# Attention over heads with another order of projections, maxima and final products, and token attention with another order of its score products

**Trace summary.** How to read it: one execution, slowest core, us unless ns; L and a number is a source line. 1 busy time by engine, 2 the same in 40 slices (tenths; PEclk the granted TensorE clock), 3 DMA queues, 4 the chain that set the end, 5 groups by cost and what they waited for, 6 DMA issues and landing times. The chain is left out here.

```text
span 1343.1 us, 17473 instructions
## 1 busy us (share of the span) xinstructions
PE 1206.5 (90%) x5812; PEld 863.3 (64%) x5812; DVE 907.5 (68%) x1580; ACT 418.9 (31%) x1120; POOL 492.9 (37%) x477
## 2 busy tenths in 40 slices
PE   6889598899999999999999999768999699788776
PEld 5766454677777777777777777546888455345433
DVE  5597855777767777676767777546455589576775
ACT  4432111133323223323323233344321344204443
POOL 4382244544344443444343442112112034443431
PEclk9979899999999999999999999879999899897888
DMA  6000330110101111110101000042000300000001
GB/s 229 1 1 1 112 132 27 44 32 25 40 25 32 30 31 31 31 31 23 39 23 39 23 16 1 1 153 100 0 1 1 121 1 1 0 1 1 0 1 63
DMA packets 22553, 49.24 MB, mean 37 GB/s; under 512 B 4257, under 2 KB 5282, under 8 KB 20962
## 3 DMA queue, kind: packets, MB, share of 16 engines
q1 hardware_dynamic: 22498, 48.53, 11.0%
HBM read 46.42 MB, written 2.10 MB: 36 GB/s over the span
## 5 line engine op out<-in xcount | busy, mean ns | idle before, releaser
L868 POOL TENSOR_TENSOR a_qT<-a_turned 128x512 f32<-128x512 f32 x64 | 81.4, 1273 | 271.6 <-DVE a_turned L1088 271.6
L1027 ACT ACTIVATE a_prob<-ps,a_bias 128x128 f32<-128x128 f32 x256 | 90.5, 366 | 174.5 <-DVE a_bias L1117 174.5
L44 PE MATMUL ps<-a_xT,a_wq 128*128 128x512 f32 x288 | 125.8, 437 | 0.2 <-DVE a_xT L56 0.2
L44 PE MATMUL ps<-a_wo,a_oT 128*128 (+1 forms) x256 | 112.5, 440 | 10.7 <-DVE a_oT L56 10.7
L1110 DVE COPY_PREDICATED ps<-a_hidden,a_fill 128x512 f32<-128x512 int32 x64 | 71.7, 1120 | 65.9 <-issue 65.3
L46 PE MATMUL ps<-a_xT,a_wq 128*128 128x512 f32 x288 | 115.0, 399 | 0.0
L45 PE MATMUL ps<-a_xT,a_wq 128*128 128x512 f32 x288 | 114.7, 398 | 0.0
L46 PE MATMUL ps<-a_wo,a_oT 128*128 (+1 forms) x256 | 102.3, 400 | 0.0
L45 PE MATMUL ps<-a_wo,a_oT 128*128 (+1 forms) x256 | 101.3, 396 | 0.0
L968 PEld LDWEIGHTS ps<-a_kT,a_qT 128*128 128x128 f32 x512 | 66.3, 192 | 41.3 <-issue 38.6
L127 POOL TENSOR_SCALAR varpe<-meanvar 128x1 f32<-128x1 f32 x64 | 21.0, 329 | 191.1 <-DVE meanvar L122 191.1
(11 more groups left out here) (317 smaller groups left out, 2918.3 us busy)
## 6 DMA issues: line engine op xcount, KB each, us to landing
a_piece<-in_a_wq SPq DMA_DIRECT2D x32, 256.0 KB, 2.6
a_piece<-in_a_wo SPq DMA_DIRECT2D x32, 256.0 KB, 3.0
f_whole<-in_f_w SPq DMA_DIRECT2D x6, 1024.0 KB, 6.1
ctxT<-in_ctxT SPq DMA_DIRECT2D x4, 1024.0 KB, 8.0
x<-in_x SPq DMA_DIRECT2D x8, 256.0 KB, 8.7
f_w<-in_f_w SPq DMA_DIRECT2D x2, 1024.0 KB, 7.2
a_wk<-in_a_wk SPq DMA_DIRECT2D x8, 256.0 KB, 2.7
a_wv<-in_a_wv SPq DMA_DIRECT2D x1, 2048.0 KB, 13.3
```

What stands on the lines that cost most here:

```text
L44: nc.tensor.matmul(out, weights[HI], moving[HI], start=first, stop=False)
L868: nc.gpsimd.tensor_tensor(dst, turned[:, slot, 0, :], turned[:, slot, 1, :], ALU.add)\
L1027: nc.scalar.activation(prob[:, slot, h, :], ps[:, S_BANK, h * P:(h + 1) * P], ACT.Exp, bias=bias[:, slot, h:h + 1], scale=scale, accum_out ...
```

**Old kernel.**

| Of the kernel before | |
|---|---|
| median of 3 runs | 1342.5 us (1342.42 to 1348.09) |
| the profiled execution, its own time | 1345.19 us |
| span of its trace | 1343.1 us |
| busy: TensorE, VectorE, ScalarE, GpSimd | 1206.5, 907.5, 418.9, 492.9 us |
| granted TensorE clock, mean | 0.952 of full speed |
| first layer: first maximum, first final product, last addition to `x` (VectorE) | 53.13, 119.82, 157.41 us from the start |
| token attention: first maximum, last addition to `x` (VectorE) | 1218.14, 1318.12 us |
| L1096, another addition of 128x512 from PSUM to `x` on VectorE, mean | 688 ns |

**Task.**

```python
def _L0_xattn_ref(q, v, k, Wq, bq, Wk, bk, Wv, bv, head_num):
    ...
    scores = jnp.einsum('bqd,bkd->bqk', Q, K) / jnp.sqrt(jnp.asarray(hd, jnp.float32))
    attn = jax.nn.softmax(scores, axis=0)          # Q, K, V: (8 * 16, 128, 32)
    res = jnp.einsum('bqk,bkd->bqd', attn, V)
    ...
def _L3_xattn_ref(query, key, value, Wq, bq, Wk, bk, Wv, bv, proj_k, proj_v, Wm, bm):
    ...
    k = jnp.einsum('bdn,nk->bdk', k, proj_k)
    v = jnp.einsum('bdn,nk->bdk', v, proj_v)
    ...
    scores = jnp.einsum('bdhn,bdhk->bhnk', q, k) / HD ** 0.5
    prob = jax.nn.softmax(scores, axis=-1)
    x = jnp.einsum('bhnk,bdhk->bdhn', prob, v)
    return _conv1x1(x.reshape(b, HD * H, -1), Wm, bm)
...
x = x + _L0_xattn_ref(_layernorm(x, axis=-1), ctx_4096, ctx_4096, ...)
...
x = x + _L2_ffn_ref(_layernorm(x, axis=-1), L2_ffn_weight, ...)
x = x + _L3_xattn_ref(_layernorm(x, axis=-1), ctx_4096, ctx_4096, ...)
```

**Change tried.** In the first layer, `Wk` and the first half of the context arrive in two parts, and the first two key projections run in two parts, too. Before the loop stand only the keys and queries of the first half; the other eight units follow in pairs behind the scores of batches 0 to 3. The split of `Wv` moves behind the copies of batch 2, the running maximum is one reduction over three lines, of which ScalarE copies one, and the exponential of a step is taken one batch later. The last total is added on TensorE; the factors are multiplied by the inverse all at once, and each batch by its factor in one instruction; the addition to `x` runs through it in another order. Keys and values of the first two batches of token attention are made in the linear layer ahead, and in its loop the next scores go ahead of the query and the output.

```diff
...
-            k.load(sp, "a0_w0", whole[:, 0, :, :], w["Wk"])
-            k.load(sp, "ctxT0", k.ctxT[:, :, 0:HALF], ctxT_dram[0])
+            for n, pair in enumerate(PAIRS):
+                k.load(sp, f"a0_w0_{n}", whole[:, 0, pair, :], w["Wk"][:, pair, :])
+                k.load(sp, f"ctxT0_{n}", k.ctxT[:, pair, 0:HALF], ctxT_dram[0][:, pair, :])
...
+            k.load(sp, "a0_w1", whole[:, 1, :, :], w["Wq"])
             k.load(sp, "ctxT1", k.ctxT[:, :, HALF:TOK], ctxT_dram[1])
-            k.load(sp, "a0_w1", whole[:, 1, :, :], w["Wq"])
...
-            sp.wait_ge(S["wk_low"], 1)
+            sp.wait_ge(S["pair_low"], 4)
             k.load(sp, "a0_w2", whole[:, 0, :, :], w["Wv"])
...
                 k.row_rstd(pool, link, 0, b)
-                if 2 <= b < 2 + C:
-                    pool.wait_ge(S["w_high"], WQ + 1)
-                    w_low(nc.gpsimd, S["wq_low"], wq_parts, 1, b - 2)
-            pool.wait_ge(S["w_high"], WV + 1)
+                if b == 1:
+                    pool.wait_ge(S["w_high"], 1)
+                for c in ({1: (0,), 2: (1,), 3: (2, 3)}.get(b, ())):
+                    w_low(nc.gpsimd, S["wq_low"], wq_parts, 1, c)
+            pool.wait_ge(S["w_high"], 2)
             for c in range(C):
                 w_low(nc.gpsimd, S["wv_low"], wkv_parts, 0, c)
...
-            for b in SUM_ON_PE[:1]:
-                difference(b)
-                pool.wait_ge(S["part_ready"], 1)
-                running_total(b, part[:, 0, :])
-            difference(NB - 1)
+                    running_total(b, part[:, 1, :])
+            difference(NB - 2)
+            pool.wait_ge(S["max_ready"], NB)
             nc.gpsimd.tensor_tensor(factor[:, :, :], runmax[:, :, :],
                                     runmax[:, NB - 1, :].unsqueeze(1).to_broadcast([P, NB, P]), ALU.subtract)\
               .then_inc(S["spread_ready"], 1)
-            pool.wait_ge(S["part_ready"], 2)
-            running_total(NB - 1, part[:, 1, :])
+            pool.wait_ge(S["part_ready"], 1)
+            running_total(NB - 2, part[:, 0, :])
+            difference(NB - 1)
+            pool.wait_ge(S["step_exp"], NB - 1)
+            nc.gpsimd.tensor_tensor(total[:, :], total[:, :], step[:, :], ALU.mult).then_inc(S["total_ready"], 1)
...
                 if half == 0:
-                    pe.wait_ge(S["kq_copied"], 12 if b < 4 else 16)
+                    pe.wait_ge(S["kq_copied"], 8 if b < 4 else 16)
...
+                                                start=half == 0 and r == 0, stop=half == 1 and r == 1 and more is None)
+                if more is not None:
+                    pe.wait_ge(S["total_ready"], NB - 1)
+                    last = nc.tensor.matmul(ps[:, KQ_BANK + b % 2, 0:P], k.ident[:, :], more[:, :], start=False, stop=True)
                 last.then_inc(S["sum_ready"], 1)
...
+                pe.wait_ge(S["probs"], b + 1)
                 for half in range(2):
-                    pe.wait_ge(S["probs"], 2 * b + half + 1)
...
-            pe.wait_ge(S["wk_low"], 1)
+            for n, pair in enumerate(PAIRS):
+                pe.wait_ge(S["pair_low"], 2 * n + 2)
+                for u in range(2):
+                    for c in range(2 * n, 2 * n + 2):
+                        last = split_product(nc, ps[:, KQ_BANK + u, :], parts(wkv_parts, c, slice(u * P, (u + 1) * P)),
+                                             parts(c_parts, c, slice(0, HALF)), c == 0, c == C - 1)
+                    if n == 1:
+                        last.then_inc(S["kq_ready"], 1)
             k.arrived(pe, "a0_k")
-            for u in range(8):
-                if u % C == 0:
-                    pe.wait_ge(S["ctx_low"], u // C + 1)
-                project(u, wkv_parts, c_parts[:, :, :, u // C * HALF:(u // C + 1) * HALF], u % C)
-                if u >= 1:
-                    turn_rows(u - 1)
+            turn_rows(0)
+            for u in (2, 3):
+                project(u, wkv_parts, c_parts[:, :, :, 0:HALF], u)
+                turn_rows(u - 1)
+            turn_rows(3)
             pe.wait_ge(S["wq_low"], C)
             pe.wait_ge(S["xt_low"], 4)
-            for u in range(8, 12):
+            for u in range(4, 8):
                 project(u, wq_parts, x_parts[0], u % C)
-                if u == 8:
-                    turn_rows(NB - 1)
+                turn_rows(u)
             for b in range(NB):
                 scores(b, 0)
                 scores(b, 1)
                 if b == 0:
+                    pe.wait_ge(S["ctx_low"], 1)
+                if b == 2:
                     pe.wait_ge(S["xt_low"], NB)
-                if b < 4:
-                    project(12 + b, wq_parts, x_parts[1], b)
-                else:
+                for u in range(8 + 2 * b, 10 + 2 * b):
+                    if u < 12:
+                        project(u, wkv_parts, c_parts[:, :, :, HALF:TOK], u % C)
+                    elif u < 16:
+                        project(u, wq_parts, x_parts[1], u % C)
+                if 4 <= b < NB - 1:
                     values(b - 4)
...
             add_heads(SUM_ON_PE[0])
+            values(3)
+            add_heads(SUM_ON_PE[1], more=total)
             values(4)
-            add_heads(SUM_ON_PE[1])
             values(5)
             pe.wait_ge(S["shifted"], 2 * NB)
...
+            for n, pair in enumerate(PAIRS):
+                k.arrived(act, f"a0_w0_{n}")
+                nc.scalar.copy(wkv_parts[:, HI, pair, :], whole[:, 0, pair, :]).then_inc(S["pair_high"], 1)
+                k.arrived(act, f"ctxT0_{n}")
+                nc.scalar.copy(c_parts[:, HI, pair, 0:HALF], k.ctxT[:, pair, 0:HALF]).then_inc(S["pair_high"], 1)
...
+            copy_kq(0, kT, 1, 0, 0)
+            copy_kq(1, kT, 1, 1, 0)
+            copy_x(0)
...
+                for u in range(8 + 2 * b, min(10 + 2 * b, 16)):
+                    copy_kq(u, kT if u < 12 else qT, 1 if u < 12 else 0, u % C, 1)
+                if b == 2:
+                    w_high(2, wkv_parts, 0)
+                if b + 1 < NB:
+                    act.wait_ge(S["max_ready"], b + 1)
+                    nc.scalar.copy(maxima[:, (b + 1) % 2, 2, :], runmax[:, b, :]).then_inc(S["max_copied"], 1)
                 for half in range(2):
                     act.wait_ge(S["shifted"], 2 * b + half + 1)
                     e = exps(b, half)
                     nc.scalar.activation(e, e, ACT.Exp, scale=scale).then_inc(S["exp_ready"], 1)
-                if b:
-                    act.wait_ge(S["step_ready"], b)
-                    nc.scalar.activation(step[:, :], step[:, :], ACT.Exp, scale=scale).then_inc(S["step_exp"], 1)
+                if b >= 2:
+                    step_exp(b - 1)
             act.wait_ge(S["spread_ready"], 1)
             nc.scalar.activation(factor[:, :, :], factor[:, :, :], ACT.Exp, scale=scale).then_inc(S["factor_ready"], 1)
+            step_exp(NB - 1)
...
-                if b:
-                    link(tt(half_max[:, 0, :], half_max[:, 0, :], half_max[:, 1, :], ALU.max))
-                    tt(runmax[:, b, :], half_max[:, 0, :], runmax[:, b - 1, :], ALU.max).then_inc(S["max_ready"], 1)
-                else:
-                    tt(runmax[:, b, :], half_max[:, 0, :], half_max[:, 1, :], ALU.max).then_inc(S["max_ready"], 1)
+                after_first(dve, S["max_copied"], b)
+                nc.vector.tensor_reduce(runmax[:, b, :], maxima[:, b % 2, 0:3 if b else 2, :].rearrange("p n q -> p q n"),
+                                        AX.X, ALU.max).then_inc(S["max_ready"], 1)
...
-                link(tt(factor[:, b, :], factor[:, b, :], inv[:, :], ALU.mult))
-                f = factor[:, b, :].unsqueeze(1).to_broadcast([P, 2 * C, P])
-                for half in range(2):
-                    e = exps(b, half).rearrange("p r c q -> p (r c) q")
-                    tt(e, e, f, ALU.mult).then_inc(S["probs"], 1)
+                e = all_exps(b)
+                tt(e, e, factor[:, b, :].unsqueeze(1).to_broadcast([P, H, P]), ALU.mult).then_inc(S["probs"], 1)
+
+            def share(first, end):
+                f = factor[:, first:end, :]
+                link(tt(f, f, inv[:, :].unsqueeze(1).to_broadcast([P, end - first, P]), ALU.mult))
...
-                x = k.x[:, b, :].rearrange("p (d c r) -> p c r d", c=C, r=R)
-                y = ps[:, Y_BANK + b % 2, :].rearrange("p (c r d) -> p c r d", c=C, r=R)
+                x = k.x[:, b, :].rearrange("p (d c r) -> p d c r", c=C, r=R)
+                y = ps[:, Y_BANK + b % 2, :].rearrange("p (c r d) -> p d c r", c=C, r=R)
                 tt(x, x, y, ALU.add).then_inc(S["added"], 1)
...
-                if b == 2:
-                    ctx_low(1)
                 if b >= 2:
                     x_low(b - 2)
+                if b == 5:
+                    dve.wait_ge(S["ctx_high"], 1)
+                    low_part(nc.vector, c_parts[:, LO, :, HALF:TOK], k.ctxT[:, :, HALF:TOK], c_parts[:, HI, :, HALF:TOK])\
+                      .then_inc(S["ctx_low"], 1)
...
-                if 5 <= b:
```

(239 more changed lines are left out.)

18 lines of the change are left out of this document (4 added, 14 removed).

**Estimate beforehand.** VectorE was taken as nearly always busy in the first layer, with GpSimd's late head sums limiting the gain, and waiting for scores in token attention; 10 + 12.5, about 22 us, gave 1320 us, 8 times in 10 within 1308 to 1332.

**Effect.** New time over old: 0.9862, so faster.

The changed kernel took 1326.67 us (median of 4 runs, 1324.23 to 1330.49) against 1345.12 us of the kernel before beside it: a ratio of 0.9862, 95% interval 0.9833 to 0.9891, about 18 us less. The profiled execution of after took 1328.0 us, its trace spans 1326.1 us, the mean granted clock is 0.956.

A forecast was written before the change was run, and what follows sets the result against it.

The forecast's parts named there:

- the terms of the first layer: First layer: 4 to 5 us from an earlier first final product, plus about 5 us in the last phase; 10 us.
- the early keys and values: Start of token attention: keys and values made earlier shorten the idle 10.31 us before the first maximum by about 5.5.
- that of token attention's loop: Scores ahead of the query: waits of 3.3 us at every second step mostly vanish, part returns; an estimated 7 us.
- the mechanism: First layer: GpSimd may start head sums only behind the split of Wv, behind six of eight interleaved projections, near 66 us.
- The scores: First layer: four of twelve projections removed ahead of the first scores, which come about 11 to 13 us earlier.
- The first final product: First layer: split, six sums and tail put it near 115 instead of 119.8 us, 4 to 5 us saved.
- The six head sums: First layer, GpSimd behind the split of Wv (about 5 us): six sums take about 38 us.
- the tail behind them: First layer, between GpSimd's six head sums and the first final product: an estimated 5 to 7 us.
- From there to the last addition: First layer's last phase, bound by VectorE: additions fall from 1.01 toward 0.69 us, separate factor products go; about 5 us.
- The new running maximum: First layer's loop: the shorter maximum eases VectorE, which was busy 19.26 of 20 us; no separate size given.

**Why the prediction was right, though its terms were not.**

The prediction was 1320 us (1308 to 1332), faster with a chance of 0.90. The kernel took 1326.67 us against 1345.12, a ratio of 0.9862 (0.9833 to 0.9891): the direction and the range held, and the forecast gain of about 22 us was about 18. That the sum came so near is luck: the terms of the first layer and of the early keys and values were too large by some 13 us together, that of token attention's loop was too small by 9, and most of it cancelled.

**The main cause of the gain is the order in token attention's loop.** With the next scores ahead of the query and the output product, the time from the first maximum to the last addition fell from 99.98 to 84.27 us; with that order alone in the kernel before it fell to 85.85 us, and the whole kernel took 1333.61 us, a ratio of 0.9915 (0.9882 to 0.9948). The step of the prediction was that waits of about 3.3 us at every second step vanish and part returns as a later query, 7 us in all. The mechanism held and the size was off by half: little returned (one wait of 2.12 us at the loop's third step). The query product waits for an addition of VectorE, and scores that stood behind it waited too; put ahead, they are ready when VectorE is, and the query has the time of a whole step to catch up. VectorE's waits for scores, without the one at the start, fell from 14.9 (25.2 - 10.3) to 2.2 us (6.8 - 4.6), 12.7 of the 15.7 us. A second effect was left out. In the kernel before, the granted clock was 0.87 from 1230 to 1321 us; after one such wait of TensorE (1.94 us) it was 0.50 from 1248.7 to 1254.8 us, and two query matmuls and eight of scores took 2.05 and 2.08 us. In the changed kernel the clock was 0.97 from 1234 to 1304 us, and the same matmuls took 1.10 and 1.14 us at a clock of 1.00. A late product there cost its wait and then ran at half speed. How the 15.7 us divide between the two was not measured apart.

**Keys and values made earlier: 5.5 us were forecast, and 2 came.** The start of token attention did shrink by 5.75 us (11.39 to 5.64). The step that failed was to take the same matmuls as free where they were moved to. In the linear layer they stand ahead of its first transposes, and TensorE runs them at its lower clock (granted 0.50 from 1166.9 to 1172 us): they start at 1166.96 us and the transposes at 1172.08, which started 0.60 us after the layer's first normalised row before and 5.19 us after it now. The linear layer grew from 40.59 to 44.34 us. By the timeline of the changed kernel:

```profile
1166.96 0.61 PE L1975 MATMUL ps<-a_ck,a_w_heads 128*128 128x32 f32 x2 [3.13 <-PEq L1537]
...
1172.08 1.97 PE L140 MATMUL ps<-ident,xn 128*128 128x128 f32 x8
...
1173.24 0.55 DVE L134 TENSOR_SCALAR xn<-x,meanvar,rstd 128x512 f32<-128x512 f32 x1 [5.27 <-PE ps L140]
```

**The first layer: 10 us were forecast, and about none came.** It ended at 160.91 us, and at 160.66, 162.28 and 162.50 us in three executions of the old code. The prediction named the mechanism, that GpSimd's head sums may start only behind the split of `Wv`, which now stands behind six of the interleaved projections, and it mis-sized three terms around it.
- The scores were to come 11 to 13 us earlier and came 7.4 earlier (45.74 instead of 53.13). The queries need the transposed rows of `x`, and with fewer projections ahead of them TensorE caught up with the engines that prepare these rows: it stood for 0.38 and 1.59 us before two of the transposes and 2.61 us before the first query product, which then ran at the lower clock (granted 0.50 from 28 to 32 us).
- The first final product was to come at 115 us and came at 122.17, with the old code at 119.82. The six head sums took 38 us, as forecast (74.13 to 112.3), but they began 3 us later than estimated, and the tail behind them was 9.9 us instead of 5 to 7: the spread of the factors on GpSimd (2.32 us), the last total, the last step, a product on TensorE, and the sum and the inverse on VectorE. Of that tail 2.3 us are TensorE's: GpSimd was through at 117.4 us, and TensorE came to the product at 119.71, from its own last head sum.
- From there to the last addition 5 us were to be saved, and 1.8 were (35.83 instead of 37.59 us). The addition fell to 0.68 us as hoped, but the seven products of the other factors by the inverse stand together (1.08 us), and VectorE waits 3.06 us for the first result that TensorE turns back. The prediction took this phase as bound by VectorE; at its start it was TensorE that bound it. Four of the eight products of the context with `Wv` now stand behind the last head sum, where the kernel before had two left at its first final product, and TensorE was busy for all of the 15.1 us from 119.7 to 134.8 us.

That GpSimd's late start, and not TensorE's added work in the loop, gave the greater part of the earlier scores back, is shown by moving only the high part of `Wv` one batch forward in the changed kernel: the first final product came at 114.09 us instead of 122.17, the layer ended 8.1 us earlier, and the kernel took 1317.13 us, a ratio to the old one of 0.9791 (0.9759 to 0.9824). With VectorE's bias additions put back in their old place instead, which removed its wait of 5.71 us for the last scores, GpSimd's last product ended at 117.3 us as without that edit (117.4). The first final product came 1.9 us earlier, but TensorE, which had waited 4.93 us for GpSimd, ran at a granted clock of 0.52 for the next 5 us, and the layer ended when it had.

The new running maximum became shorter, as the prediction had it, on an engine that no longer set the pace of the loop. Two merges of two SBUF lines each took 1.11 and 1.32 us while GpSimd worked (0.29 us when it did not); the one reduction takes 0.60 us, and 0.61 us with GpSimd busy, by these lines of the changed kernel's timeline, the second of which lies inside GpSimd's split from 69.14 to 74.19 us:

```profile
55.45 0.60 DVE L496 TENSOR_REDUCE a_runmax<-a_maxima 128x128 f32<-128x384 f32 x1
...
70.08 0.61 DVE L496 TENSOR_REDUCE a_runmax<-a_maxima 128x128 f32<-128x384 f32 x1
```

The Trainium skill says in "SBUF — State Buffer", section "SBUF: two separate sides", that an instruction of VectorE with two SBUF inputs and a GpSimd instruction that reads SBUF take a shared pair of ports in turn, each for its whole length; the trace agrees, with 1.11 and 1.32 us against 0.29 for two inputs and no difference for one. But VectorE was no longer what the loop waited for: it stood idle for 10.30 us at batch 4.

**What to carry to other kernels.**

In a stream that runs in order, a product that waits for a late partner should not stand ahead of one that feeds the bottleneck: turning the two around was worth more here than all the rest, and cost nothing. Before the start of a loop is brought forward, look for the chain that starts last and see in each engine's order what stands ahead of it: the first layer's scores came 7.4 us earlier, and one cast that stood behind the copies of a later batch gave it back; moved one batch forward, it let the layer end 8.1 us earlier. Work moved into another layer is free only where that layer's engine is not the one on the path at that moment.

**What the runs showed of the hardware.**

The same small matmuls of keys and values took as long at their new place as at the old one (0.61, 0.63, 0.80 and 0.79 us for the first four pairs at both). Each time TensorE came to them from a pause (3.13 us at the new place, 5.31 at the old), and the granted clock was 0.50, the lower level: from 1166.9 to 1172 us in the changed kernel, and from 1206 to 1218 us in the kernel before. In the loop, at a clock of 1.00, the same four pairs took 0.41, 0.40, 0.49 and 0.48 us (from 1248.57 us in the changed kernel). And a tiny GpSimd instruction can be stretched by a long VectorE one: the single product of 2.26 us by the factors left GpSimd's addition to a variance, which takes 0.22 us alone, at 2.17 us (by the timeline of the changed kernel), off the path here.

```profile
136.41 2.26 DVE L522 TENSOR_TENSOR ctxT<-ctxT,a_factor 128x2048 f32<-128x2048 f32 x1
...
136.58 2.17 POOL L127 TENSOR_SCALAR varpe<-meanvar 128x1 f32<-128x1 f32 x1 [19.16 <-DVE meanvar L122]
```
